# Two steps of three head pairs a turn in place of three steps of two pairs, in a two-layer graph attention kernel on one core

## What was changed

A turn has two steps of three pairs: the even step holds both pairs of layer 1 (of the graph two turns back) and pair 0 of layer 0, the odd step holds pairs 1 to 3 of layer 0. Heads take six PSUM banks; `attended` is written in two parts into the banks of heads 4 and 5; jobs have two banks of their own and borrow those of heads 0, 1 and 2. The high and low parts of h0T and the values of layer 0 have two buffers each. The pipeline begins one turn earlier and ends one turn later. The order of every queue is new. Shown are the constants, the banks, TensorE's waits and the new orders of TensorE and ScalarE.

```diff
-    STEPS = 3
-    HEADS = 4
-    FIRST_TURN, LAST_TURN = -1, G + 1
+    STEPS = 2
+    PAIRS = 3
+    HEADS = 2 * PAIRS
+    FIRST_TURN, LAST_TURN = -2, G + 2
...
+    def pair_exists(S, q):
+        n, u = divmod(S, STEPS)
+        return exists(n - 2) if u == 0 and q < 2 else exists(n)
...
     JOBS = {
-        ("qk0", 2): (1, 0), ("out0", 0): (2, -1), ("qk0", 3): (0, 0),
-        ("turn1", 0): (1, -1), ("v0", 0): (2, 0), ("v0", 1): (0, 0), ("qk1", 0): (1, -1), ("qk1", 1): (2, -1),
-        ("turn0", 0): (0, 1), ("v1", 0): (1, -1), ("out1", 0): (2, -2), ("qk0", 0): (0, 1), ("qk0", 1): (2, 1),
+        ("out1", 0): (0, 0, -3), ("v0", 0): (0, 1, 0),
+        ("qk0", 1): (0, 0, 0), ("qk0", 2): (0, 1, 0), ("qk0", 3): (0, 2, 0), ("turn0", 0): (0, 3, 1),
+        ("out0", 0): (1, 0, -1), ("v0", 1): (1, 1, 0), ("v1", 0): (1, 0, -2),
+        ("turn1", 0): (1, 2, -1), ("qk0", 0): (1, 1, 1), ("qk1", 0): (1, 3, -1), ("qk1", 1): (1, 4, -1),
     }
-    BANKS = 3
+    OWN = 2
+    BANKS = OWN + 3
...
-        h0T_hi = sb("h0T_hi", [P, K, N], F32R)
-        h0T_lo = sb("h0T_lo", [P, K, N], F32R)
+        h0T_hi = sb("h0T_hi", [P, 2, K, N], F32R)
+        h0T_lo = sb("h0T_lo", [P, 2, K, N], F32R)
...
-        values0 = sb("values0", [P, T, INNER0])
+        values0 = sb("values0", [P, 2, T, INNER0])
...
         head_bank = [bank(f"head{h}") for h in range(HEADS)]
-        attended = bank("attended")
-        jobs = [bank(f"jobs{b}") for b in range(BANKS)]
+        attended = head_bank[4:6]
+        jobs = [bank(f"jobs{b}") for b in range(OWN)] + head_bank[:BANKS - OWN]
...
 # attend: in two parts, pairs (0, 1) and (2,), after all heads of the step are turned
+                    wait_if(pe, probsT_written, heads_to(S, HEADS - 1))
...
 # score
+                    if q == 2:
+                        wait_if(pe, attn_low, parts_to(S - 2, 1))
+                    wait_job_banks(S, (2 * q, 2 * q + 1))
...
 # job
                 wait_if(pe, job_drained[b], bank_jobs_before(n, j))
+                if b >= OWN:
+
+                    h, S = b - OWN, STEPS * n + JOBS[j][0]
+                    turned = latest_step(S - 1, h // 2)
+                    if turned is not None:
+                        pe.wait_ge(probsT_written, heads_to(turned, h))
+                    if turned != S - 1 and pair_exists(S, h // 2):
+                        pe.wait_ge(scores_taken, heads_to(S, h))
...
 # the order on TensorE
                 S = STEPS * n
                 attend(S - 2)
                 score(S)
+                job(n, ("out1", 0))
+                job(n, ("v0", 0))
+                turn_probs(S - 1)
+                job(n, ("qk0", 1))
                 job(n, ("qk0", 2))
-                job(n, ("out0", 0))
-                turn_probs(S - 1)
                 job(n, ("qk0", 3))
+                job(n, ("turn0", 0))
...
                 S = STEPS * n + 1
                 attend(S - 2)
                 score(S)
+                job(n, ("out0", 0))
+                job(n, ("v0", 1))
+                job(n, ("v1", 0))
+                turn_probs(S - 1)
                 job(n, ("turn1", 0))
-                job(n, ("v0", 0))
-                job(n, ("v0", 1))
-                turn_probs(S - 1)
+                job(n, ("qk0", 0))
                 job(n, ("qk1", 0))
                 job(n, ("qk1", 1))
...
 # the order on ScalarE, odd step
                 S = STEPS * n + 1
-                attended_high(S - 2)
-                job(n, ("turn1", 0))
+                attended_high(S - 2, 0)
+                attended_high(S - 2, 1)
                 exps(S, 0)
-                job(n, ("v0", 0))
                 exps(S, 1)
+                exps(S, 2)
+                exps(S, 3)
+                exps(S, 4)
                 job(n, ("v0", 1))
+                exps(S, 5)
+                job(n, ("v1", 0))
                 for h in range(HEADS):
                     copy_turned(S - 1, h)
+                job(n, ("turn1", 0))
+                job(n, ("qk0", 0))
...
                 job(n, ("qk1", 0))
-                exps(S, 2)
                 job(n, ("qk1", 1))
-                exps(S, 3)
```

More of the change, by code:

```diff
@@ L42, in clamp, with pairs_to, heads_to, parts_to @@
         return min(max(g, 0), G)
-    def step_exists(S):
+    def pair_exists(S, q):
         n, u = divmod(S, STEPS)
[L46 to L50, removed]
+        return exists(n - 2) if u == 0 and q < 2 else exists(n)
+    ALL_PAIRS = [(S, q) for S in range(STEPS * FIRST_TURN, STEPS * LAST_TURN + STEPS) for q in range(PAIRS)
+                 if pair_exists(S, q)]
+    def pairs_to(S, q):
+        return sum(1 for pair in ALL_PAIRS if pair <= (S, q))
+    def heads_to(S, h):
+        return 2 * pairs_to(S, h // 2) - (1 - h % 2 if pair_exists(S, h // 2) else 0)
+    def parts_to(S, part):
+        return sum(1 for pair in ALL_PAIRS if pair[1] in (0, 2) and pair <= (S, 2 * part))
+    def latest_step(S, q):
+        return max((pair[0] for pair in ALL_PAIRS if pair[1] == q and pair[0] <= S), default=None)
     JOBS = {
[3 rows of a table removed]
-    }
-    BANKS = 3
-    WARM = (32, 24)
[4 rows of a table added]
+    }
+    OWN = 2
+    BANKS = OWN + 3
     SPLIT = ("qk0", "qk1", "turn0", "turn1")
     def job_exists(n, j):
-        return exists(n + JOBS[j][1])
+        return exists(n + JOBS[j][2])
+    def bank_of(j):
+        return JOBS[j][1]
     def bank_jobs_before(n, j):
-        bank = JOBS[j][0]
-        total = sum(clamp(n + shift) for b, shift in JOBS.values() if b == bank)
+        total = sum(clamp(n + shift) for _, b, shift in JOBS.values() if b == bank_of(j))
         for other in JOBS:
@@ L70, in bank_jobs_before, with bank_jobs_before_step @@
                 return total
-            total += JOBS[other][0] == bank and job_exists(n, other)
+            total += bank_of(other) == bank_of(j) and job_exists(n, other)
+    def bank_jobs_before_step(S, b):
+        n, u = divmod(S, STEPS)
+        return sum(clamp(n + shift) + (step < u and exists(n + shift))
+                   for step, bank, shift in JOBS.values() if bank == b)
     def filled(n, j):
@@ L79, in splits_before @@
     def splits_before(n, j):
-        total = sum(clamp(n + shift) for (name, _), (_, shift) in JOBS.items() if name in SPLIT)
+        total = sum(clamp(n + shift) for (name, _), (_, _, shift) in JOBS.items() if name in SPLIT)
         for other in JOBS:
@@ L242, in graph_attention, with attention_part, attended_part @@
         block = ctx.enter_context(nc.Block())
-        def attention_output(S, tile0, tile1):
-            u = S % STEPS
-            return tile0[:, 2 * u:2 * u + 2, :] if u < 2 else tile1[:, :, :]
+        def attention_part(S, part, tile0, tile1):
+            if S % STEPS:
+                return tile0[:, 3, :] if part else tile0[:, 1:3, :]
+            return tile0[:, 0, :] if part else tile1[:, :, :]
+        def attended_part(part):
+            return attended[1][:, 0:N] if part else attended[0][:, :].rearrange("p (q n) -> p q n", q=2)
         @block.sync
@@ L361, in _ @@
                 normalize(S, 1)
+                normalize(S, 2)
+                if n == FIRST_TURN + 1:
+                    weights_low(W0_V)
+                scale0(n + 2)
+                normalize(S, 3)
+                normalize(S, 4)
+                normalize(S, 5)
+                if n == 0:
+                    weights_low(WO0_ALL)
+                add_bias0(n - 1)
+                add_bias1(n - 2)
+                S = STEPS * n + 1
+                normalize(S, 0)
+                normalize(S, 1)
                 scale1(n - 1)
@@ L444, in _ @@
                 S = STEPS * n
-                attended_high(S - 2)
+                if n == FIRST_TURN + 1:
+                    for p in W0_QK:
+                        weights_high(p)
+                attended_high(S - 2, 0)
+                attended_high(S - 2, 1)
                 exps(S, 0)
-                job(n, ("qk0", 2))
                 exps(S, 1)
-                if n == 0:
-                    job(n, ("qk0", 3))
                 exps(S, 2)
                 exps(S, 3)
+                job(n, ("v0", 0))
@@ L453, in _ @@
+                exps(S, 4)
+                exps(S, 5)
                 for h in range(HEADS):
                     copy_turned(S - 1, h)
-                if n != 0:
-                    job(n, ("qk0", 3))
+                job(n, ("qk0", 1))
+                job(n, ("qk0", 2))
+                job(n, ("qk0", 3))
+                job(n, ("turn0", 0))
+                if n == FIRST_TURN + 1:
+                    weights_high(W0_V)
                 S = STEPS * n + 1
-                attended_high(S - 2)
@@ L466, in _ @@
+                job(n, ("qk0", 0))
+                if n == FIRST_TURN + 1:
+                    weights_high(WO0_ALL)
                 job(n, ("qk1", 0))
-                exps(S, 2)
                 job(n, ("qk1", 1))
-                exps(S, 3)
[L470 to L473, removed]
                 if n == 0:
```

(159 more changed lines are left out.)

211 lines of the change are left out of this document (87 added, 124 removed).

## The computation

```python
def layer(h, adj, Wq, Wk, Wv, Wo, bo):           # layer 0: 8 heads of 64, layer 1: 4 heads of 64
    q, k, v = heads(h @ Wq), heads(h @ Wk), heads(h @ Wv)
    sim = where(adj, q @ k.T * 64 ** -0.5, very_negative)
    return join(softmax(sim) @ v) @ Wo + bo

h = relu(layernorm(x))
x = x + layer0(layernorm(h) * gamma + beta, adj | eye, ...)
h = relu(layernorm(x))
x = x + layer1(h, adj, ...)
```

## Where the time went without the edit

| | before |
|---|---|
| time, median of 3 runs | 1133.89 us (1132.0 to 1134.26) |
| profiled execution: its time / its span | 1133.24 us / 1131.5 us |
| TensorE matmul busy | 1110.3 us, 98% |
| VectorE busy | 854.2 us, 75% |
| ScalarE busy | 825.1 us, 73% |
| GpSimd busy | 576.3 us, 51% |
| chain that ended last | TensorE 96% |

### One profiled run, no edit

The page is one execution under the profiler, slowest core; times in us unless marked ns, Lnnn a source line. Parts: engine busy times, 40 slices in busy tenths (PEclk is TensorE's granted clock), DMA queues, the critical chain, the costliest instruction groups (busy, mean ns, idle before and its releaser), DMA issues.

```text
span 1131.5 us, 28325 instructions
## 1 busy us (share of the span) xinstructions
PE 1110.3 (98%) x9912; PEld 981.2 (87%) x9912; DVE 854.2 (75%) x3044; ACT 825.1 (73%) x2377; POOL 576.3 (51%) x654
## 2 busy tenths in 40 slices
PE   8799999999999999999999999999999999999996
PEld 7688988888888888888988888989898989898985
DVE  6677877777877777877787777787777778777753
ACT  5577777777777777777777777877777867677764
POOL 5545454545454545454545455555555454545442
PEclk9999999999999999999999999999999999999999
DMA  5001011111011111011110011110011110011000
GB/s 165 22 25 34 4 34 32 34 34 34 5 34 32 34 34 34 4 34 32 34 34 21 17 34 32 34 34 19 19 32 34 34 34 11 27 32 34 23 13 20
DMA packets 47756, 34.86 MB, mean 31 GB/s; under 512 B 19456, under 2 KB 46848, under 8 KB 47616
## 3 DMA queue, kind: packets, MB, share of 16 engines
q1 hardware_dynamic: 47328, 33.04, 9.8%
q10 hardware_dynamic: 288, 0.00, 0.0%
HBM read 24.64 MB, written 8.39 MB: 29 GB/s over the span
## 4 chain that ended last, share of the span: by engine, by line
PE 96%; ACT 2%; DVE 1%; POOL 1%; issue 0%; POOLq 0%
PE jobs L784 48%; PE attended L734 16%; PE head L776 14%; PE head L759 13%; PE jobs L856 3%; PE jobs L863 1%; ACT probs L401 1%; DVE probs L516 0%; DVE attn_lo L533 0%; POOL probs L309 0%; ACT probsT L410 0%; ACT weights_hi L393 0%; ACT attn_hi L417 0%; ACT qk_hi L431 0%; DVE h0T_lo L633 0%
## 5 line engine op out<-in xcount | busy, mean ns | idle before, releaser
L309 POOL TENSOR_TENSOR probs<-probs,inverse 128x512 f32<-128x512 f32 x384 | 409.7, 1081 | 465.2 <-DVE inverse L527 465.2
L401 ACT ACTIVATE probs<-probs,shift 128x256 f32<-128x256 f32 x768 | 380.6, 499 | 93.5 <-DVE shift L516 93.5
L516 DVE CUSTOM_DVE_ANT_0 probs<-head,mask 128x256 f32<-128x256 f32 x768 | 275.7, 419 | 0.2 <-issue 0.2
L410 ACT ACTIVATE probsT<-head 128x512 f32<-128x512 f32 x384 | 195.3, 591 | 6.4 <-PE head L776 6.4
L734 PE MATMUL attended<-probsT,values 128*64 128x256 f32 x1536 | 187.0, 385 | 0.9 <-ACT probsT L410 0.9
L776 PE MATMUL head<-identity,probs 128*128 128x128 f32 x1536 | 184.5, 273 | 2.7 <-POOL probs L309 2.6
L776 PEld LDWEIGHTS head<-identity,probs 128*128 128x128 f32 x1536 | 171.1, 140 | 8.5 <-POOL probs L309 3.8
L784 PE MATMUL jobs<-h0T_hi,weights_hi 128*128 128x256 f32 x512 | 153.3, 299 | 3.6 <-DVE h0T_lo L633 3.3
L734 PEld LDWEIGHTS attended<-probsT,values 128*64 128x64 f32 x1536 | 101.4, 136 | 56.3 <-issue 1.8
L401 ACT ACTIVATION_READ_ACCUMULATOR probs<-probs,shift 128x1 f32 x768 | 145.9, 190 | 0.0
L784 PE MATMUL jobs<-h0T_lo,weights_hi 128*128 128x256 f32 x512 | 145.2, 284 | 0.0
(11 more groups left out here) (75 smaller groups left out, 2454.2 us busy)
## 6 DMA issues: line engine op xcount, KB each, us to landing
x_in<-in_x SPq DMA_DIRECT2D x32, 256.0 KB, 3.1
x_again<-in_x SPq DMA_DIRECT2D x32, 256.0 KB, 3.4
out_x<-y SPq DMA_DIRECT2D x32, 256.0 KB, 2.2
adj<-in_adj SPq DMA_DIRECT2D x64, 64.0 KB, 2.4
weights<-in_w SPq DMA_DIRECT2D x8, 128.0 KB, 3.2
weights<-in_w SPq DMA_DIRECT2D x1, 768.0 KB, 8.2
weights<-in_w SPq DMA_DIRECT2D x1, 512.0 KB, 6.1
weights<-in_wo SPq DMA_DIRECT2D x1, 512.0 KB, 6.7
```

The source lines that it names most:

```text
L309: pool.tensor_tensor(head, head, inverse[:, S % 2, h, :].unsqueeze(2).to_broadcast([P, T, N]), ALU.mult).then_inc(probs_written, 1)
L401: last = act.activation(head, head, ACT.Exp, bias=shift[:, S % 2, h, t:t + 1], scale=-1.0, accum_out=sums[:, S % 2, h, t:t + 1])
L410: act.activation(probsT[:, h, :, :], head_bank[h][:, :].rearrange("p (t n) -> p t n", t=T), ACT.Copy).then_inc(probsT_written, 1)
L516: last = dve.tensor_tensor_reduce(out=probs[:, k, h, t, :], in0=head_bank[h][:, t * N:(t + 1) * N], in1=mask[:, t, :], scale=-SCALE, scala ...
```

## Measured

Change in run time: +7.2%.

| | before | after |
|---|---|---|
| time, median | 1134.08 us (1132.0 to 1135.52, 4 runs) | 1215.86 us (1214.12 to 1216.08, 4 runs) |
| ratio after / before | | 1.072 (95% interval 1.0706 to 1.0735) |
| span of the profiled execution | 1131.5 us | 1214.0 us |

The account below looks back on a forecast made before the run. TensorE was taken to bound the kernel: 1134 - 17 (fewer switches) + 26 (wait ahead of qk1) + 3 (ends) = 1146 us, leaned a little lower to 1143 us, range 1114 to 1168.

Parts of the forecast that it names:

- the slower side: Whole kernel: slower by over 0.2% given chance 0.55, against 0.38 for faster and 0.07 for within 0.2%.
- 26 us of loss: Odd step: TensorE waits about 0.8 us a turn ahead of qk1, 26 us in all.
- ScalarE's chain: Odd step: exponentials, value copies, six turned copies, h1T's parts end at about 13.2 us; TensorE reaches qk1 at 12.3 us.
- just covered: The other new waits, for borrowed banks and the attended parts, were expected just covered; no loss entered the sum.
- TensorE bounds the kernel before: Steady turn of 34.5 us without TensorE idle time; 32 turns make 1104 us, about 28 us fill and empty the pipeline.
- Fewer switches between kinds of matmul: TensorE: 14 switches a turn become 8, at 0.09 us each; about 0.55 us a turn saved, 17 us in all.
- The exponentials start 2.0 us after the first score: Odd step, ScalarE: estimated start of the exponentials, about 2.0 us from the step's first score, opening the 13.2 us chain.
- TensorE's way to qk1: Odd step: scores 2.3, out0 2.8, v0 and v1 2.8, turns 2.5, then 0.4, qk0 1.5: 12.3 us.
- The ends cost 3 us: Pipeline a turn deeper, almost empty first step, three pairs in the last: about 3 us more at the ends.
- The way to the faster side: Exponentials start some 0.8 us sooner, the qk1 wait vanishes: 1134 - 17 + 3 = 1120 us; faster had chance 0.38.

## Review

### Why the prediction was wrong

The changed kernel takes 1215.9 us against 1134.1, a ratio of 1.072. The prediction said 1143 us with a range up to 1168: the right side, far too little. That it chose the slower side is luck: its 26 us of loss stood for a wait on ScalarE's chain that turned out to be 0.2 us a turn.

**The main cause.** In the odd step TensorE waits for VectorE at two places, and both come from the order of VectorE's queue and from two instructions in it that take about twice as long as before. First, VectorE makes h0T_lo (the low part of the turned h0) before it drains the attended parts, and the new scores of the third pair need the banks in which these lie; TensorE loses 0.94 us. Second, VectorE runs norm0_apply (the last step of the normalization of h0) before it adds the result of out0, the output projection of layer 0, to x_mid, and v1, the value projection of layer 1, needs out0's bank; TensorE loses 1.0 us. With h0T_lo moved behind the masks the kernel took 1194.9 us, with x_mid moved ahead of norm0_apply 1183.2 us, with both 1157.9 us: 58 of the 82 us go with these two places in a queue. Of the rest, the trace of the run with both shows 14.9 us in the ends and 10.2 us in the middle.

**The step that failed.** The prediction put the waits for the borrowed banks and for the attended parts at nothing, as "just covered", without a sum. They cost 1.94 us a turn, and 58 us went with the two moves that remove them. Even a sum would have needed one thing more: at the durations of the kernel before, h0T_lo is 0.69 us shorter and the two instructions of norm0_apply together 0.66 us, which would leave about 0.25 and 0.35 us of the two waits (an estimate from these durations and the measured waits).

**VectorE's durations were not constants.** h0T_lo takes 0.73 us in the kernel before and 1.42 us after, the normalization of h0 0.41 and 0.74 us, the clipped x 0.35 and 1.05 us, while instructions that read the scores or projections from PSUM kept their time (0.42 and 0.69 us). The long ones read and write SBUF while GpSimd works. For h0T_lo a run shows that GpSimd is the reason (below); norm0_apply was back at 0.41 us in its new place; for the clipped x no run shows it. In one turn of the changed kernel GpSimd's first addition ran from 565.65 to 566.94 us, h0T_lo from 566.01 to 567.49, GpSimd's second addition, begun at 566.88, took 1.74 us in place of 1.29: each stood behind the other. With only GpSimd's additions moved to its idle time h0T_lo took 0.75 us and the kernel 1197.0 us, 19 us less. That overlaps with the gain of h0T_lo's own move, as both remove the third pair's wait. The Trainium skill, page "SBUF — State Buffer", section "SBUF: two separate sides", says that a VectorE instruction with two SBUF inputs, such as h0T_lo, and a GpSimd instruction that reads SBUF take a shared pair of ports under an exclusive lock, held for the whole instruction, and the other "fully blocks". The trace agrees to within 0.2 us: h0T_lo took 0.75 us over its 0.73, where 0.93 us of GpSimd's first addition were left, and GpSimd's second addition took 0.45 us over its 1.29, where 0.61 us of h0T_lo were left.

**Point by point.**

- TensorE bounds the kernel before: right. Its middle 28 turns show no idle time at all, 34.15 us each. The prediction took a window of 34.5 us for a turn, so it had 28 us outside the 32 turns where there are 41.
- Fewer switches between kinds of matmul save 0.55 us a turn: the direction was right, the size about twice too large. With both moves of VectorE a turn takes 34.47 us, and 0.56 us of that are still waits (0.27 idle ahead of qk1, 0.15 in the scores and 0.14 in the turns over the same blocks elsewhere), so TensorE's own work is about 33.9 us, 0.24 us less than before. That figure is worked out, not measured with every wait gone. The switches themselves are visible: behind `attend` the scores' second matmul starts 0.22 us after the first, later ones 0.12. The Trainium skill, page "TensorEngine Tiling (Array Packing)", section "Key Properties", says that changing the tiling mode drains the engine. The 0.1 us agree with that between tiles of 128x64, 64x128 and 128x128, but do not show it: behind the turns the projections' second matmul also starts 0.20 us after the first, and there both tiles are 128x128.
- ScalarE's chain (exponentials, copies and the high part of h1T, the turned input of layer 1) delays qk1, the query and key projections of layer 1, by 0.8 us a turn: wrong as a cause. The chain took 15.2 us in place of 13.2 from the first score, but TensorE came to qk1 2.5 us later than reckoned as well, 1.9 us of it at the two places, and only 0.2 us were lost there. With only v1's copy moved behind h1T's high part the time stayed at 1215.3 us; ScalarE then stood idle 1.29 us until a head was turned. With both moves of VectorE the chain took 13.2 us, as summed, but TensorE's way to qk1 about 12.9 us and not 12.3, so a wait of 0.3 us was left, not 0.8.
- The exponentials start 2.0 us after the first score: they started 3.0 us after it. With both moves of VectorE they start 2.15 us after it, so the estimate held for an undisturbed queue.
- The ends cost 3 us: they cost 18. The start up to graph 3 and the end from graph 31 on take 193.4 us against 175.1. TensorE's idle time in them is 34.0 us against 21.2, 12.8 us more; the rest goes with a lower granted clock, 0.88 against 0.97 in the start and 0.97 against 1.00 at the end. An estimate from the means of the start: some 21 us at the lower level, 1.2 GHz, against 6. TensorE idled 17.3 us in that start in place of 10.4. No run changed the ends alone; that the extra turn and its thin first steps cause this is argued, not shown.
- The way to the faster side, 1120 us with no wait on ScalarE's chain: it did not come. With both moves of VectorE, GpSimd's additions moved and v1's copy moved, the kernel still took 1157.0 us, 2.1% over the kernel before, most of it in the ends (15.6 of 23.8 us of span).

### What to carry to other kernels

When steps are made larger and banks are shared, each new wait is a sum of its own: what is in the releasing engine's queue ahead of the release, at the durations that it will have there. Here VectorE was busy 75% of the time before, and still the places of 1.4 us of its work each, at two points of its queue, went with 58 us, 5% of the time, while the engine that bounds the kernel kept the same work. A duration of VectorE on SBUF data can depend on the company it was measured in: look at what GpSimd does at the new time.

### What the runs showed of the hardware

- VectorE and GpSimd on SBUF data at the same time: h0T_lo 0.73 us alone and 1.42 us beside GpSimd, and back at 0.75 us when GpSimd's work alone was moved. VectorE's masks, which read the scores from PSUM, took 0.42 us each in both kernels. Not every pass over SBUF was longer: the statistics of x took 0.41 us each in both kernels, also where GpSimd multiplied at the same time, as here in the changed kernel:

```profile
557.24 0.73 DVE L566 BATCH_NORM_STATS2 stats<-x_in 128x6 f32<-128x256 f32 x2
...
557.28 3.09 POOL L339 TENSOR_TENSOR probs<-probs,inverse 128x512 f32<-128x512 f32 x3 [12.37 <-DVE inverse L554]
```

- Repairs can overlap: the move of GpSimd's additions (19 us) and the move of h0T_lo (21 us) both remove the same wait of the third pair, whereas the two moves of VectorE remove different ones and add up (21.0 + 32.7 against 58.0 us).
- The mean granted clock of the start was 0.97 where TensorE idled 10.4 us of it, 0.88 where it idled 17.3 us, and 0.90 with 18.0 us in the run with both moves of VectorE: more idle time than before, but the total alone does not order the three. The middle ran at 1.00 in both kernels, also with 1.8 us idle in each odd step.
